# Expert rows scattered ahead of the expert stage, and results added in DRAM

**Profile.** How to read it: one execution, slowest core, us unless ns; L and a number is a source line. 1 busy time by engine, 2 the same in 40 slices (tenths; PEclk the granted TensorE clock), 3 DMA queues, 4 the chain that set the end, 5 groups by cost and what they waited for, 6 DMA issues and landing times.

```text
span 592.5 us, 13116 instructions
## 1 busy us (share of the span) xinstructions
PE 466.6 (79%) x3996; PEld 394.7 (67%) x3997; DVE 378.9 (64%) x892; ACT 261.6 (44%) x804; POOL 367.5 (62%) x382
## 2 busy tenths in 40 slices
PE   0788767977869577999999759999999999999400
PEld 0667534645546366999999748888888888888300
DVE  5966798999999888566665534344434443444198
ACT  2489981323225242454443425455444545455200
POOL 3345699768553302777777856777777777777300
PEclk9999886779689679999999869999999999999755
DMA  7011111011511040333442122333333333323396
GB/s 239 1 37 37 38 49 25 20 34 40 197 28 46 20 138 18 103 103 102 112 134 90 50 63 81 106 101 102 100 104 105 98 101 102 106 97 106 126 410 218
DMA packets 37348, 56.15 MB, mean 95 GB/s; under 512 B 16192, under 2 KB 27072, under 8 KB 37312
## 3 DMA queue, kind: packets, MB, share of 16 engines
q1 hardware_dynamic: 24448, 32.15, 16.1%
q0 software_dynamic: 9728, 21.02, 11.2%
q10 hardware_dynamic: 3136, 2.53, 1.5%
HBM read 38.82 MB, written 16.85 MB: 94 GB/s over the span
## 4 chain that ended last, share of the span: by engine, by line
POOL 40%; DVE 20%; issue 15%; PE 7%; DMA 2%; ACT 1%; SPq 0%; POOLq 0%; DVEq 0%; ACTq 0%
POOL y_dram L681 12%; POOL xg L669 12%; POOL table_dram L639 12%; DVE res L1267 4%; DVE mm L1031 4%; PE bank L454 3%; DVE tmp_s L1017 2%; POOL em L654 1%; DVE rsb L952 1%; DVE yab L950 1%; DMA yl<-y_dram 1%; POOL ef L655 1%; DVE t L1038 1%; DMA xg<-xn_dram,tok 1%; PE bank L1367 1%
## 5 line engine op out<-in xcount | busy, mean ns | idle before, releaser
L454 PE MATMUL bank<-wu,th_hi 88*128 (+2 forms) x672 | 161.8, 311 | 9.9 <-DVE th_lo L1185 5.9
L454 PEld LDWEIGHTS bank<-wu,th_hi 88*128 88x128 f32 (+1 forms) x672 | 115.6, 193 | 17.9 <-issue 8.7
L454 PE MATMUL bank<-wu,tx_hi 128*128 128x352 f32 (+1 forms) x416 | 115.2, 338 | 3.5 <-DVE th_lo L1243 1.6
L639 POOL DMA_INDIRECT table_dram<-pair,slot_i x64 | 68.5, 1070 | 54.6 <-DVE slot_i L1172 35.4
L454 PE MATMUL bank<-wu,th_lo 88*128 (+2 forms) x336 | 99.6, 296 | 0.0
L681 POOL DMA_INDIRECT y_dram<-y_sb,tab x80 | 79.1, 989 | 31.7 <-issue 22.3
L1237 DVE TENSOR_TENSOR act_h<-act_s,bank 128x176 f32<-128x176 f32 x80 | 27.1, 338 | 107.9 <-ACT act_s L906 79.8
L669 POOL DMA_INDIRECT xg<-xn_dram,tok x80 | 77.7, 971 | 25.4 <-issue 24.4
L454 PEld LDWEIGHTS bank<-wu,tx_hi 128*128 128x128 f32 x416 | 75.9, 193 | 7.7 <-issue 6.8
L454 PE MATMUL bank<-wu,tx_lo 128*128 128x352 f32 (+1 forms) x208 | 68.1, 327 | 0.0
L454 PEld LDWEIGHTS bank<-wu,th_lo 88*128 88x128 f32 (+1 forms) x336 | 64.8, 193 | 0.0
(11 more groups left out here) (184 smaller groups left out, 977.0 us busy)
## 6 DMA issues: line engine op xcount, KB each, us to landing
stage_w<-in_w_units SPq DMA_DIRECT2D x14, 608.0 KB
yl<-y_dram SPq DMA_DIRECT2D x16, 512.0 KB, 10.1
res<-in_x SPq DMA_DIRECT2D x4, 512.0 KB, 9.3
xdt_dram<-xdt SPq DMA_DIRECT2D x8, 256.0 KB, 2.2
xb<-xdt_dram SPq DMA_DIRECT2D x64, 32.0 KB, 1.8
xn_dram<-xn SPq DMA_DIRECT2D x16, 128.0 KB, 1.7
out<-res SPq DMA_DIRECT2D x16, 128.0 KB, 6.7
raw<-in_w_units SPq DMA_DIRECT2D x3, 608.0 KB, 4.8
```

The costliest lines, as they stand in the source:

```text
L454: last = nc.tensor.matmul(out_ap, a, b, start=(i == 0), stop=(i == n - 1))
L639: pool.indirect_dma_start(out=table_d, out_offset=bass.IndirectOffsetOnAxis(ap=slot_i[:, i:i + 1], axis=0), in_=pair[:, i:i + 1], in_offse ...
```

**Timings so far.**

| what | before |
|---|---|
| time, median of 3 runs | 590.44 us (589.22 to 594.42) |
| span of the profiled execution | 592.5 us |
| mean granted TensorE clock, profiled execution | 0.899 |
| busy: TensorE / VectorE / ScalarE / GpSimd | 466.6 / 378.9 / 261.6 / 367.5 us |
| GpSimd, 64 table scatters: busy, mean, idle before them for issue, all | 68.5 us, 1.07 us, about 0.30 us each |
| GpSimd, 80 result scatters: busy, mean | 79.1 us, 0.99 us |
| GpSimd, 80 gathers of rows: busy, mean | 77.7 us, 0.97 us |
| VectorE, 64 weighted additions at the end: busy, mean | 27.1 us, 0.48 us |
| moved by DMA in all | 56.15 MB |

**Task.**

```python
topk_w, topk_idx = top_k(softmax(x @ gate_w.T), 4)
topk_w = topk_w / topk_w.sum(-1, keepdims=True)
combine = (one_hot(topk_idx, 16) * topk_w[..., None]).sum(1)
shared = silu_mul(x @ shared_gate_up.T, 704) @ shared_down.T
shared = shared * sigmoid(x @ shared_gate_vec.T)
for e in range(16):
    h = silu_mul(x @ expert_gate_up[e].T, 176)
    acc += (h @ expert_down[e].T) * combine[:, e:e + 1]
out = x_before_norm + shared + acc
```

**Change tried.**

- Zeroed rows are stored over the whole slot area (rows_dram, 80 x 128 rows of 1,152 bytes) and over the second of two sums (acc_dram) during the scan.
- In the shared stage GpSimd scatters whole rows: each tile's normalised rows, with the token's 16 expert weights and its number behind them, go to their four slots. Slots are no longer interleaved.
- The tile's expert numbers are worked out on VectorE, in a few wide instructions.
- The expert stage loads each tile with a plain transfer from SyncE's queue, into eight buffers. The expert weight is applied in the product that makes act_h. GpSimd copies the 128 token numbers out of the loaded rows and scatters the result into one of two sums in DRAM, with addition. The first sum starts from the residual with the shared part.
- The turned rows, the turned products and the results have two PSUM banks each.
- The expert numbers are read from two registers at the start of each turn of eight tiles (four tiles and read one turn ahead before), and VectorE reads them as well.
- At the end the two sums are loaded from two queues, added, and stored.

```diff
+            def clear(i):
+                if i < XT // CLEAR:
+                    sp.dma_start(rows_t[:, i * CLEAR:(i + 1) * CLEAR, :],
+                                 pad_row[:, :].unsqueeze(1).to_broadcast([P, CLEAR, XW])).then_inc(pads_stored, 16)
+                elif i < XT // CLEAR + 4:
+                    i -= XT // CLEAR
+                    sp.dma_start(acc_t[1][:, 4 * i:4 * i + 4, :],
+                                 pad_row[:, 0:D].unsqueeze(1).to_broadcast([P, 4, D])).then_inc(acc_zeroed, 16)
...
             for step in range(-PAIRS, NT + 5):
+                clear(step + PAIRS)
...
+            for k in range(E - SH):
+                sp.wait_ge(unit_lo_made, k + 1)
+                load_unit(k + 2, k % 2)
+                next_rows(k)
+                if k >= 2:
+                    store_res(k - 2)
...
+                    sp.wait_ge(index_made, k - XR + 1)
+                    sp.wait_ge(e_gated_made, k - XR + 1)
+                    load_rows(k, j)
...
-            for i in range(NT * TOPK):
-                pool.indirect_dma_start(out=table_d, out_offset=bass.IndirectOffsetOnAxis(ap=slot_i[:, i:i + 1], axis=0),
-                                        in_=pair[:, i:i + 1], in_offset=None).then_inc(table_written, 16)
...
-            for e in range(1, E):
-                small(nc.gpsimd.tensor_scalar(em[:, :], rconst("tiles")[0:1, :], incl[0:1, e:e + 1], None, ALU.is_ge))
-                small(nc.gpsimd.tensor_tensor(ef[:, e % 2, :], ef[:, (e - 1) % 2, :], em[:, :], ALU.add))
...
+            for k in range(NT):
+                s = k % XG
+                pool.wait_ge(rows_in[s], 16 * (k // XG + 1))
+                nc.gpsimd.tensor_copy(xg[:, s, D:D + E + 1], meta[:, k, :]).then_inc(meta_put, 1)
+                pool.wait_ge(meta_put, k + 1)
+                for j in range(TOPK):
+                    i = k * TOPK + j
+                    pool.indirect_dma_start(out=rows_d, out_offset=bass.IndirectOffsetOnAxis(ap=slot_i[:, i:i + 1], axis=0),
+                                            in_=xg[:, s, :], in_offset=None).then_inc(rows_placed[s], 16)
+            def index(k):
+                s = k % XR
+                pool.wait_ge(gathered[s], 16 * (k // XR + 1))
+                if k >= XR:
+                    pool.wait_ge(scattered[k % 2], 16 * (k - XR + 2) // 2 if k % 2 == 0 else 16 * ((k - XR + 1) // 2))
+                nc.gpsimd.tensor_copy(idx_i[:, s:s + 1], row_slot(k)[:, D + E:D + E + 1]).then_inc(index_made, 1)
...
+            for k in range(XT):
                 if k + XG < XT:
-                    gather(k + XG)
+                    index(k + XG)
+                pool.wait_ge(e_y_made, k + 1)
+                pool.wait_ge(index_made, k + 1)
                 if k >= 2:
-                    pool.wait_ge(e_y_made, k - 1)
-                    pool.indirect_dma_start(out=y_d, out_offset=bass.IndirectOffsetOnAxis(ap=tab[:, k - 2:k - 1], axis=0),
-                                            in_=y_sb[:, k % 2, :], in_offset=None).then_inc(scattered[k % 2], 16)
+                    pool.wait_ge(scattered[k % 2], 16 * (k // 2))
+                pool.indirect_dma_start(out=acc_d[k % 2], out_offset=bass.IndirectOffsetOnAxis(ap=idx_i[:, k % XR:k % XR + 1], axis=0),
+                                        in_=y_sb[:, k % 2, :], in_offset=None, compute_op=ALU.add).then_inc(scattered[k % 2], 16)
...
-                nc.vector.tensor_tensor(act_h[:, par * EI:(par + 1) * EI], act_s[:, 0:EI], bank[1 + par][:, EI:2 * EI], ALU.mult).then_inc(e_gated_made, 1)
+                nc.vector.scalar_tensor_tensor(out=act_h[:, par * EI:(par + 1) * EI], in0=act_s[:, 0:EI],
+                                               scalar=row_slot(j)[:, bass.ds(D + e, 1)], in1=bank[1 + par][:, EI:2 * EI],
+                                               op0=ALU.mult, op1=ALU.mult).then_inc(e_gated_made, 1)
...
-                if not isinstance(k, int) or k >= 1:
-                    pe.wait_ge(e_y_made, k)
-                split3(bank[7][:, 0:D], [((et_hi[par][:, c, :], et_lo[par][:, c, :]),
+                if not isinstance(k, int) or k >= 2:
+                    pe.wait_ge(e_y_made, k - 1)
+                split3(bank[6 + par][:, 0:D], [((et_hi[par][:, c, :], et_lo[par][:, c, :]),
...
+            for u in range(PAIRS):
+                dve.wait_ge(sums_in[u], 32)
+                nc.vector.tensor_tensor(sum0[:, 2 * u:2 * u + 2, :], sum0[:, 2 * u:2 * u + 2, :], sum1[:, 2 * u:2 * u + 2, :],
+                                        ALU.add).then_inc(sum_made, 1)
```

More of the change, by code:

```diff
@@ L51 @@
 XT = 80
-ROWS = T * TOPK
 ER = 17
+XW = D + 32
+XR = 8
+PADS = T
+AR = T + P
 WU = K2 * 2 * EI
@@ L270, in build, with row_slot @@
         stage_d = y_sb[:, :, :].rearrange("p a d -> p (a d)")
-        table_d = nc.dram_tensor("table_dram", (P * XT, 1), I32, kind="Internal").ap()
-        y_d = nc.dram_tensor("y_dram", (ROWS + P * XT, D), F32, kind="Internal").ap()
-        out_v = out.rearrange("b (g p) d -> g b p d", p=P)
+        xg_b = stage_w[:, 0, 0:XG * XW].rearrange("p (s c) -> p s c", c=XW)
+        def row_slot(j):
+            s = j % XR
+            return xg[:, s, :] if s < XG else xg_b[:, s - XG, :]
+        rows_d = nc.dram_tensor("rows_dram", (XT * P, XW), F32, kind="Internal").ap()
+        acc_d = [nc.dram_tensor(f"acc_dram{i}", (AR, D), F32, kind="Internal").ap() for i in range(2)]
+        out_v = out.rearrange("b (g p) d -> g p b d", p=P)
         xdt_d = nc.dram_tensor("xdt_dram", (NT, P, D), F32, kind="Internal").ap()
@@ L358, in build @@
         rconsts_in = sem("rconsts_in")
-        pairs_made = sem("pairs_made")
-        table_cleared = sem("table_cleared")
+        tokens_made = sem("tokens_made")
+        pads_made = sem("pads_made")
+        pads_stored = sem("pads_stored")
+        acc_zeroed = sem("acc_zeroed")
+        acc_ready = sem("acc_ready")
+        combine_made = sem("combine_made")
+        meta_put = sem("meta_put")
+        rows_placed = [sem(f"rows_placed{i}") for i in range(XG)]
         routing_steps = sem("routing_steps")
@@ L376, in build @@
         unit_lo_made = sem("unit_lo_made")
-        rows_in = [sem("rows_in0"), sem("rows_in1")]
+        rows_in = [sem(f"rows_in{i}") for i in range(XG)]
         s_x_turned = sem("s_x_turned")
@@ L389, in build @@
         s_added = sem("s_added")
-        gathered = [sem(f"gathered{i}") for i in range(XG)]
+        gathered = [sem(f"gathered{i}") for i in range(XR)]
+        index_made = sem("index_made")
         e_x_turned = sem("e_x_turned")
@@ L403, in build @@
         scattered = [sem("scattered0"), sem("scattered1")]
-        y_in = [sem(f"y_in{q}") for q in range(NT)]
+        sums_in = [sem(f"sums_in{u}") for u in range(PAIRS)]
         sum_made = sem("sum_made")
         pad_zeroed = sem("pad_zeroed")
-        tile_steps = sem("tile_steps")
         def rconst(name):
@@ L437, in expert_tiles, with tile_experts, read, now @@
         def expert_tiles(eng, step):
-            rounds = (XT - 2) // XG
-            for k in range(1, XG + 2):
-                step(k, k // XG, k % XG)
+            rounds = (XT - 2) // XR
+            for j in range(1, XR + 2):
+                step(j, 0, j)
             with eng.Fori(1, rounds) as i:
[L443 to L446, removed]
+                for j in range(2, XR + 2):
+                    step(i * XR + j, i, j)
+            for j in range(2, XT - rounds * XR):
+                step(rounds * XR + j, rounds, j)
+        def tile_experts(eng):
+            regs = [eng.alloc_register("packed0"), eng.alloc_register("packed1")]
+            def read(n):
+                for h in range(2):
+                    at = n * 2 + h
+                    eng.reg_load(regs[h], epack[0:1, at:at + 1] if isinstance(at, int) else epack[0:1, bass.ds(at, 1)])
+            def now():
+                lo, hi = (eng.snap(r) for r in regs)
+                return [lo // E ** j % E for j in range(XG)] + [hi // E ** j % E for j in range(XG + 2)]
+            return read, now
         def split3(out_ap, pairs):
@@ L464, in build @@
         EARLY = 4
+        CLEAR = 5
         SPLIT = NT - 3
@@ L495, in _ @@
             sp.dma_start(rcst[:, :], rcst_in).then_inc(rconsts_in, 16)
-            sp.wait_ge(pairs_made, 2)
-            sp.dma_start(table_d.rearrange("(p t) o -> p (t o)", t=XT), init[:, :]).then_inc(table_cleared, 16)
+            sp.wait_ge(pads_made, 3)
+            rows_t = rows_d.rearrange("(t p) c -> p t c", p=P)
+            acc_t = [a.rearrange("(t p) d -> p t d", p=P) for a in acc_d]
+            def clear(i):
[6 more added lines that the diff above has]
+                                 pad_row[:, 0:D].unsqueeze(1).to_broadcast([P, 4, D])).then_inc(acc_zeroed, 16)
+                elif i == XT // CLEAR + 4:
+                    for a in acc_t:
+                        sp.dma_start(a[:, NT, :], pad_row[:, 0:D]).then_inc(acc_zeroed, 16)
             for step in range(-PAIRS, NT + 5):
+                clear(step + PAIRS)
```

(149 more changed lines are left out.)

140 lines of the change are left out of this document (63 added, 77 removed).

**Outcome.** Faster: a run takes 3.7% less time than it did.

| what | before | after |
|---|---|---|
| time, median of 4 runs each on one chip | 592.43 us | 570.31 us (568.53 to 572.31) |
| ratio after / before | | 0.9633, 95% interval 0.957 to 0.9696 |
| span of the profiled execution | 592.5 us | 568.5 us |
| mean granted TensorE clock | 0.899 | 0.911 |
| moved by DMA in all | 56.15 MB | 78.97 MB |

The kernel is 3.7% faster, 22 us by the medians. Ratios and their intervals leave out executions more than 1.5% above the fastest of the same kernel. The profiled executions differ by 24.0 us, and three places account for them. The first and last result scatter of each kernel frame the expert stage. The view of the result tensor gives for them the minimum, median and maximum duration in ns, and the first and last start; the first line is of before.

A forecast was written before the change was run, and what follows sets the result against it. GpSimd was taken to set the expert stage's pace, with TensorE close behind. 590 - 10 (expert stage) - 7 (handover) - 13 (tail) + 5 (clearing and routing) = 565 us, range 549 to 597.

The forecast's parts named there:

- the expert stage: From 346 to 556 us: without 80 gathers on GpSimd, 12 us gained over 80 tiles, about 10 after per-turn number reads.
- the tail: From 559.28 us to the end: fewer bytes read and eight adds, about 20 us instead of 33, 13 us gained.
- the handover: From shared to expert stage: 22 us of tile-number work moves from GpSimd to VectorE, 7 us gained.
- the clearing and the routing: Before the first scatter: clearing 14 MB of DRAM early and the routing steps cost perhaps 5 us.
- the floor: In the expert stage: TensorE's own time per tile, about 2.42 us (2.57 x 47.2/50), to which the tile falls from 2.57.
- Doubling the PSUM banks helps to reach that floor and no more: In the expert stage: doubled banks only help the tile reach TensorE's own 2.42 us, with no gain beyond it.
- Reading the experts' numbers at each turn: In the expert loop: reading at each turn instead of ahead gives some back, 12 us of gain counted as 10.
- The way to the other side: Expert stage: if additions land 2.5 us later, two result buffers set 2.85 us a tile, about 597 us; slower 0.16.

**Why the prediction was right, and where it was so by chance.**

565 us was predicted and 570.31 us measured, from a time before of 590.44 us and 592.43 us in the respective runs: 25 us of gain expected, 22 measured. The main causes of the gain are the shorter tail, 13.8 us in the profiled executions (from the last landing to the end 34.13 and 20.38 us), and the faster expert stage, 10.9 us (198.8 to 187.9 us between first and last result scatter). Each part of the sum came out near its number: 13 us for the tail, 10 for the expert stage, and 7 less 5 for the handover, where 0.7 us came.

- **The tail was right in size.** 13 us were expected from reading 4 MB instead of 8, and from eight additions instead of 64. The mean DMA rate stayed (309 and 307 GB/s), and 13.8 us came. It was priced by the bytes; in the chain of waits of before it is VectorE's additions that run from 565.87 us to the end, so both had to go. No experiment was made on it; the two traces show it.
- **That GpSimd bound the expert stage was right.** Its scatter, its gather and their issue followed one another without a wait, 2.57 us a tile. With only the PSUM banks doubled in the kernel before, it took 589.59 us, a ratio of 0.996 with an interval that holds 1, and its scatters came no faster.
- **The size of the expert stage was right, its cause wrong.** The step that failed is the floor: "the tile falls from 2.57 us to about TensorE's own 2.42 us", taken as TensorE's busy share of the pace. That busy share is no floor. With plain scatters in place of the additions the tile took 2.21 us, and TensorE still showed 47.6 busy us in 50. What stopped the changed kernel at 2.38 us is the addition: without it the kernel took 553.24 us, a ratio of 0.9333 against 0.9633, 3.0% or about 17 us less. The wrong floor and the missing price of the addition nearly cancelled; that the sum fits is luck.
- **"Doubling the PSUM banks helps to reach that floor and no more" is doubtful.** With single banks put back into the changed kernel, the ratio went from 0.9633 to 0.9747, about 7 us, with intervals that overlap. Without the additions it went from 0.9333 to 0.9452, 7 us again, but the expert stage of the profiled executions grew by 3.4 us only. So a part of the 10.9 us needs the double banks; how large it is stays open.
- **Reading the experts' numbers at each turn was priced at 2 us (12 less 10), which was low.** Without the additions each turn of eight tiles took 1.1 us more than eight of TensorE's tiles of 2.11 us, 8 us over the stage. What in the turn costs this was not tried.
- **The way to the other side had the right cause and the wrong path.** It was priced for an addition that lands 2.5 us later than a plain scatter and acts through the two result buffers. It landed 1.4 us later (3.80 against 2.44 us), for which the same working gives 2.30 us a tile ((3.2 + 1.4)/2), less than the 2.42 us of the floor, so no loss; and yet the additions cost 13 us in the stage. With four result buffers the kernel took 566.3 us, and the pace went only from 2.38 to 2.34 us, 3 us of these 13. In that run's trace the order of scatters into one sum is what is left: landing and 0.76 us of issue, 4.65 us for two tiles, while GpSimd's steps go down to 1.92 us. That is read, not tried.
- **The handover was wrong by itself.** 7 us were expected, less 5 us for the clearing and the routing. The wait of TensorE for the first gather, 7.2 us, did go, and the row scatters ended at 333.3 us as forecast. The first result of the shared stage came 4.3 us later, near those 5: the shared stage began 1.0 us later, so the clearing of 14 MB ahead of it accounts for at most that much, and VectorE worked 3.2 us on the expert weights before it. What failed is that the tile numbers were moved from GpSimd to VectorE at no price. They stood 4.2 us in front of a subtraction that TensorE waits for, the shared stage ran 8.2 us later, and the first result scatter started only 0.7 us earlier. Cut in three pieces after three successive tiles, they cost nothing that shows: the kernel took 564.21 us, the step from the second to the third shared tile fell from 11.3 to 6.9 us, and the first scatter started 3.5 us sooner.

**What to carry to other kernels.**

A busy share of 95% at full clock is not a floor: look in the timeline for tiles that nothing held, and count how many instructions the same busy time does. Here 47.2, 47.3 and 47.6 busy us of 50 held 312, 346 and 357 matmuls.

Adding in DRAM saves a final pass, but each scatter then lands later, occupies its issuer longer and waits for the one before it into the same sum. So price it as a chain and not as a copy: here a landing of 3.8 us and 0.76 us of issue, over two sums, give 2.3 us a tile, and 2.34 to 2.38 were measured. More than two sums were not tried. When two waits of a loop end together, taking one away gains little; four result buffers brought 3 us.

Work moved to an engine with idle time is not free. Here one piece of 4.2 us in front of an instruction that another engine waits for cost 4 us, and three pieces of it cost nothing that shows.

**What the runs showed of the hardware.**

An indirect scatter of 128 rows of 1 KB with addition is recorded on GpSimd with 1.56 us against 0.97 us without, in otherwise the same kernel, and its landing took 3.80 us against 2.40 us for the last one. From 450 to 500 us, in the expert stage, the DMA engines' busy share was 0.67 with additions and 0.40 without, at 116 and 123 GB/s. GpSimd's copy of one column of 128 numbers, issued right behind the scatter, had a median of 0.78 us with additions and 0.19 us without; from 360 to 520 us its record starts in both 0.96 to 1.01 us behind the scatter's start, so with additions it lies partly inside the scatter's record. Whether it is itself slower or waits inside its record for the scatter was not tried. Two scatters with addition, into different sums, started as close as 1.92 us.
